# Gated cross-attention layer with linear attention and a ternary feed-forward: 33-column key-value product, and other orders in the opening, the border and the end

## The diff under test

Five parts. (1) The values of a head are stored beside one column of ones, 33 columns in all; the key-value product moves 33 columns, and ScalarE's copy is two instructions, the second of which repeats the denominator 32 times. (2) In the feed-forward, VectorE does the first product of tile i - 1 ahead of the output row, ScalarE does the first silu ahead of rounding h to bf16, and GpSimd's preparation of the next tile waits until VectorE has rounded this one. (3) At the end, the gate products of tile 22 stand after the projection of tile 24, and VectorE's norm of tile 24 among the products of tile 22. (4) At the border of the two phases the products of tiles 1 and 2 stand elsewhere. (5) In the opening, biases, feature maps and mask are loaded by ScalarE's queue in whole rows and turned by TensorE, and the query weights are set up later.

```diff
 # (1)
-    VROW = HD + NH * HD + HD
+    HV = HD + 1
-            vones = sb("vones", [P, NT, VROW])
+            vones = sb("vones", [P, NT, NH * HV])
...
-                        pool.tensor_copy(vones[:, :, 0:HD], mask_of(b, HD)).then_inc(ones_ok, 1)
-                        pool.tensor_copy(vones[:, :, HD + NH * HD:VROW], mask_of(b, HD)).then_inc(ones_ok, 1)
+                        pool.tensor_copy(one_columns(), mask_of(b, NH)).then_inc(ones_ok, 1)
...
-                        nc.scalar.activation(kv_sb[:].rearrange("f p e -> f (p e)"), kv_bank(b)[:], ACT.Copy).then_inc(kv_ok, 1)
+                        src = kv_bank(b)[:, 0:NP * HV].rearrange("f (i w e) -> f i w e", w=2, e=HV)
+                        pairs = [[NP * 2 * HD, P], [4 * HD, NP // 2]]
+                        nc.scalar.activation(bass.AP(kv_sb, 0, pairs + [[3 * HD, 2], [1, HD]]), src[:, :, :, 0:HD], ACT.Copy)
+                        nc.scalar.activation(bass.AP(kv_sb, HD, pairs + [[HD, 2], [1, HD]]),
+                                             src[:, :, :, HD:HV].to_broadcast((P, NP // 2, 2, HD)), ACT.Copy).then_inc(kv_ok, 1)
...
-                                    last = nc.tensor.matmul(
-                                        kv_bank(b)[q * FD:(q + 1) * FD, p * 2 * HD:(p + 1) * 2 * HD].rearrange("f (a e) -> f a e", a=2),
-                                        kmap[0:n, kmap_tile(b, j), (k * KC + c) * FD:(k * KC + c + 1) * FD],
-                                        v_and_ones(j, n, h, ones_first=p % 2), start=(j == 0), stop=(j == NT - 1))
+                                    f0 = (k * KC + c) * FD
+                                    last = nc.tensor.matmul(kv_bank(b)[q * FD:(q + 1) * FD, p * HV:(p + 1) * HV],
+                                                            kmap[0:n, kmap_tile(b, j), f0:f0 + FD], vones[0:n, j, h * HV:(h + 1) * HV],
+                                                            start=(j == 0), stop=(j == NT - 1))
 # (2) GpSimd, ScalarE, VectorE
                         if t + 1 < NTILE:
+                            pool.wait_ge(ln, (t + 1) * LN_STEPS)
                             lo_part(t + 1)
                             x_part(t + 1)
...
+                        silu(i - 1, 0)
+                        if i == 3:
+                            silu(i - 1, 1)
                         h_bf16(i)
-                        silu(i - 1, 0)
+                        if i > 3:
+                            silu(i - 1, 1)
                         base_row(i)
...
                         rounded(i)
-                        if i < NTILE - 1:
-                            out_row(i - 3)
+                        if i > 3 and i < NTILE - 2:
+                            products(i - 1, 0)
+                        out_row(i - 3)
+                        if i < NTILE - 2:
+                            for j in range(1 if i > 3 else 2, JB):
+                                products(i - 1, j)
+                            u_scale(i - 1)
 # (3) VectorE, TensorE
+                    residual_norm(NTILE - 1)
+                    products(NTILE - 3, 0)
+                    weighted(NTILE - 1)
+                    scales(NTILE - 1)
+                    products(NTILE - 3, 1)
+                    rounded(NTILE - 1)
...
-                        gate_values(i - 1)
+                        if i < NTILE - 2:
+                            gate_values(i - 1)
                     project(NTILE - 1)
-                    gate_values(NTILE - 2)
-                    gate_values(NTILE - 1)
+                    for t in range(NTILE - 3, NTILE):
+                        gate_values(t)
 # (5) loads of the opening
+                    for i, n in enumerate(("L0_xattn_bq", "L0_xattn_bk")):
+                        act.dma_start(bias_nat[i * KC:(i + 1) * KC], a[n].rearrange("(c p) -> c p", p=P)).then_inc(small_ld, 16)
+                    for i, n in enumerate(("L0_xattn_Wqf", "L0_xattn_Wkf")):
+                        act.dma_start(fmap_nat[:, i, :], a[n]).then_inc(small_ld, 16)
...
```

More of the change, by code:

```diff
@@ L166, in flamingo_gated_layer @@
             mask_nat = recip[0:B, 0:SK]
-            fmap_nat = attn_sb[0:FD].rearrange("p a c t -> p (a c t)")[:, 0:2 * P].rearrange("p (i d) -> p i d", i=2)
+            fmap_nat = attn_sb[0:FD].rearrange("p a c t -> p (a c t)")[:, 0:2 * HD].rearrange("p (i d) -> p i d", i=2)
+            fmap_4 = attn_sb[0:FD].rearrange("p a c t -> p (a c t)")[:, 3 * P:5 * P].rearrange("p (i d) -> p i d", i=2)
+            bias_nat = attn_sb[0:2 * KC].rearrange("p a c t -> p (a c t)")[:, 2 * HD:2 * HD + P]
             bank = [mem.enter_context(nc.psum_tensor(f"bank{i}", [P, 512], F32)) for i in range(2)]
@@ L193, in flamingo_gated_layer @@
             ATTN_BANKS = (6, 7)
-            small_ld, bv_ld, wq_ld, wv_ld, wo_ld, x_ld = (sem(n) for n in (
-                "small_ld", "bv_ld", "wq_ld", "wv_ld", "wo_ld", "x_ld"))
+            small_ld, bv_ld, gates_ld, wq_ld, wv_ld, wo_ld, x_ld = (sem(n) for n in (
+                "small_ld", "bv_ld", "gates_ld", "wq_ld", "wv_ld", "wo_ld", "x_ld"))
             wk_ld = [sem(f"wk_ld{m}") for m in range(KC)]
@@ L335, in setup_bank, with value_columns, one_columns @@
                 return bank[ATTN_BANKS[n % 2]]
[L337 to L342, removed]
+            SMALL_LOADS = 5
+            def value_columns(j, n):
+                return vones[0:n, j, :].rearrange("p (h e) -> p h e", e=HV)[:, :, 0:HD]
+            def one_columns():
+                return vones[:].rearrange("p j (h e) -> p j h e", e=HV)[:, :, :, HD]
             def kmap_tile(b, j):
@@ L489, in _ @@
                     load_key_weight(3)
[L490 to L495, removed]
                     load_weight("v", wv_ld)
-                    sp.dma_start(bias_col[:, 0, :], a["L0_xattn_bq"].rearrange("(c p) -> p c", p=P),
-                                 allow_slow_non_contiguous=True).then_inc(small_ld, 16)
                     load_weight("q", wq_ld)
                     sp.dma_start(bv_bc[:], a["L0_xattn_bv"].partition_broadcast(P)).then_inc(bv_ld, 16)
-                    sp.dma_start(gates[:, 0:1], a["g_xattn"].partition_broadcast(P)).then_inc(bv_ld, 16)
-                    sp.dma_start(gates[:, 1:2], a["g_ffn"].partition_broadcast(P)).then_inc(bv_ld, 16)
                     load_ctx(0, 1)
+                    sp.dma_start(gates[:, 0:1], a["g_xattn"].partition_broadcast(P)).then_inc(gates_ld, 16)
+                    sp.dma_start(gates[:, 1:2], a["g_ffn"].partition_broadcast(P)).then_inc(gates_ld, 16)
                     def group(g, mode):
@@ L555, in store_tile @@
                         sp.dma_start(out_rows[t * P:(t + 1) * P, :], o_sb[:, t % 2, :]).then_inc(out_st, 16)
-                    for i in range(2, NTILE):
+                    for i in range(2, NTILE - 1):
                         if i == 4:
@@ L563, in _ @@
                         turn_h(i)
-                        if 3 <= i < NTILE - 1:
+                        if i >= 3:
                             store_tile(i - 3)
+                    turn_h(NTILE - 1)
+                    turn_u(NTILE - 3)
                     turn_u(NTILE - 2)
                     store_tile(NTILE - 4)
-                    store_tile(NTILE - 3)
                     turn_u(NTILE - 1)
-                    store_tile(NTILE - 2)
-                    store_tile(NTILE - 1)
+                    for t in range(NTILE - 3, NTILE):
+                        store_tile(t)
                     sp.wait_ge(out_st, 16 * NTILE)
@@ L593, in masked_bias_and_ones @@
                             pool.wait_ge(setup_lo, START_DONE)
-                            pool.wait_ge(bv_ld, 16 * BV_LOADS)
+                            pool.wait_ge(bv_ld, 16)
                         else:
@@ L607, in rstd @@
                                            ).then_inc(rstd_ok, 1)
+                    pool.wait_ge(small_ld, 16 * SMALL_LOADS)
+                    pool.tensor_copy(fmap_4.rearrange("f i (h d) -> f i h d", h=HPC),
+                                     fmap_nat.rearrange("f i (o d) -> f i o d", o=1).to_broadcast((FD, 2, HPC, HD))).then_inc(fmap_ok, 1)
                     pool.wait_ge(zeroed, 2 + 4 * (SKE - SK))
@@ L649, in _, with round_u @@
                     groups(group)
[L651 to L662, removed]
+                    def round_u(t):
+                        pool.wait_ge(us_ok, t + 1)
+                        if t:
+                            pool.wait_ge(uq_ok, 2 * t)
+                        for w in range(2):
+                            half = slice(w * HID // 2, (w + 1) * HID // 2)
+                            pool.tensor_scalar(uround[:, half], u[:, half], us[:, 3:4], ROUND, ALU.mult, ALU.add
+                                               ).then_inc(uround_ok, 1)
+                    for i in range(2, NTILE - 1):
+                        round_u(i - 2)
+                        front(i)
+                    front(NTILE - 1)
+                    for t in range(NTILE - 3, NTILE):
+                        round_u(t)
```

(123 more changed lines are left out.)

9 lines of the change are left out of this document (5 added, 4 removed).

## What the kernel has to compute

```python
# heads: (B, 16, S, 32); x and ctx are float32
q_prime = relu(einsum('bhnd,fd->bhnf', q, Wqf))
k_prime = relu(einsum('bhnd,fd->bhnf', k, Wkf)) * mask
kv = einsum('bhnf,bhne->bhfe', k_prime, v)
out = einsum('bhmf,bhfe->bhme', q_prime, kv) / (einsum('bhmf,bhf->bhm', q_prime, k_prime.sum(tokens)) + 1e-8)
x = x + tanh(g_xattn) * (heads_joined(out) @ Wo.T + bo)          # attention of _layernorm(x) over ctx
h = layernorm(x); h = h * rsqrt(mean(h * h) + eps) * w_norm
value, gate = split(act_quant(h) @ weight_quant(w_gv).T)          # 2048 each
u = value * silu(gate)
x = x + tanh(g_ffn) * (layernorm(x) + act_quant(u) @ weight_quant(w_out).T)
```

## Baseline

| | us |
|---|---|
| time, median of 3 (lowest to highest) | 1289.47 (1288.4 to 1290.92) |
| profiled execution: its own time / its span | 1287.79 / 1286.0 |
| busy over the span: PE, PEld, DVE, ACT, POOL | 1243.1, 978.0, 779.4, 543.0, 258.1 |
| 170 to 900 us (attention): PE, DVE busy of 730 | 730.00, 383.06 |
| 1000 to 1230 us (feed-forward): PE, DVE busy of 230 | 216.94, 203.30 |
| 1250 to 1286 us (the end): PE busy of 36 | 24.83 |

### One profiled run, no edit

The page is one execution under the profiler, slowest core; times in us unless marked ns, Lnnn a source line. Parts: engine busy times, 40 slices in busy tenths (PEclk is TensorE's granted clock), DMA queues, the critical chain, the costliest instruction groups (busy, mean ns, idle before and its releaser), DMA issues.

```text
span 1286.0 us, 29170 instructions
## 1 busy us (share of the span) xinstructions
PE 1243.1 (97%) x12579; PEld 978.0 (76%) x12579; DVE 779.4 (61%) x1326; ACT 543.0 (42%) x926; POOL 258.1 (20%) x239
## 2 busy tenths in 40 slices
PE   7999999999999999999999999999979999999987
PEld 6898989989898998889899888888644454444443
DVE  5155526536662752665375356535698888888884
ACT  4454454534334343433434343343444444444442
POOL 1011102101110110111111011112144334433431
PEclk9999999999999999999999999999999999999999
DMA  6335423332232323223232323252534443444432
GB/s 182 97 109 162 120 65 108 94 89 65 79 99 56 101 71 88 65 84 106 61 88 67 88 68 94 85 155 76 184 88 103 102 112 91 107 109 101 97 72 66
DMA packets 182458, 123.85 MB, mean 96 GB/s; under 512 B 123258, under 2 KB 148378, under 8 KB 182202
## 3 DMA queue, kind: packets, MB, share of 16 engines
q1 hardware_dynamic: 182330, 121.98, 34.7%
HBM read 79.87 MB, written 19.40 MB: 77 GB/s over the span
## 4 chain that ended last, share of the span: by engine, by line
PE 71%; DVE 21%; ACT 4%; issue 2%; DMA 1%; SPq 0%; ACTq 0%; POOL 0%; DVEq 0%
PE m_banks L1214 16%; PE m_banks L1215 15%; PE m_banks L1216 15%; PE bank L1315 7%; PE m_banks L1358 7%; DVE um L1038 4%; DVE u L1034 4%; PE bank L1291 3%; DVE hround L1025 3%; PE m_banks L1447 2%; PE bank L1331 2%; ACT sg L759 2%; DVE h L1014 2%; DVE bn L1000 1%; DVE hs L1015 1%
## 5 line engine op out<-in xcount | busy, mean ns | idle before, releaser
L1214 PE MATMUL m_banks<-ctxT_hi,wkT_hi 128*128 128x362 f32 x512 | 172.4, 337 | 1.7 <-DVE wkT_lo L893 1.2
L785 ACT ACTIVATE kT_qT<-m_banks,bias_col 128x361 f32<-128x361 f32 x128 | 71.9, 564 | 240.0 <-PE m_banks L1216 238.3
L1126 DVE SCALAR_TENSOR_TENSOR vones<-m_banks,maskT,bv_masked 128x512 f32<-128x512 f32 (+1 forms) x96 | 71.9, 749 | 163.8 <-PE m_banks L1216 163.8
L1215 PE MATMUL m_banks<-ctxT_lo,wkT_hi 128*128 128x362 f32 x512 | 168.7, 329 | 0.0
L1216 PE MATMUL m_banks<-ctxT_hi,wkT_lo 128*128 128x362 f32 x512 | 168.3, 329 | 0.0
L913 DVE TENSOR_TENSOR ctxT_lo<-bank,ctxT_hi 128x512 fp32r<-128x512 f32 (+1 forms) x95 | 62.7, 660 | 173.2 <-ACT ctxT_hi L685 173.0
L1214 PE MATMUL m_banks<-wvT_hi,ctxT_hi 128*128 128x512 f32 (+1 forms) x384 | 157.6, 410 | 0.0
L597 POOL TENSOR_TENSOR bv_masked<-bv_bc,maskT 128x1536 f32<-128x1536 f32 x32 | 89.8, 2808 | 326.0 <-DVE vones L1126 320.9
L1216 PE MATMUL m_banks<-wvT_hi,ctxT_lo 128*128 128x512 f32 (+1 forms) x384 | 151.2, 394 | 0.0
L1215 PE MATMUL m_banks<-wvT_lo,ctxT_hi 128*128 128x512 f32 (+1 forms) x384 | 151.2, 394 | 0.0
L1474 PE MATMUL m_banks<-wgvT,hT 128*128 128x512 bf16 x560 | 130.0, 381 | 21.5 <-DVE u L1034 21.5
(11 more groups left out here) (144 smaller groups left out, 2252.0 us busy)
## 6 DMA issues: line engine op xcount, KB each, us to landing
w_stage<-in_L_ffn_w_gv SPq DMA_DIRECT2D x32, 512.0 KB, 4.1
ctx_nat<-in_ctx SPq DMA_DIRECT2D x31, 512.0 KB, 5.0
w_stage<-in_L_ffn_w_out SPq DMA_DIRECT2D x16, 512.0 KB, 4.3
ctx_nat<-in_ctx SPq DMA_DIRECT2D x32, 210.0 KB, 5.3
attn_scratch<-attn_sb SPq DMA_DIRECT2D x32, 200.0 KB, 3.9
attn_in<-attn_scratch SPq DMA_DIRECT2D x25, 256.0 KB, 3.2
x_in<-in_x SPq DMA_DIRECT2D x25, 256.0 KB, 3.8
out_dram<-o_sb SPq DMA_DIRECT2D x25, 256.0 KB, 2.3
```

What stands on the lines that cost most here:

```text
L785: nc.scalar.activation(kT[:, c, :], m_bank(("kt", r, c))[:, 0:SK], ACT.Identity, bias=bias_col[:, 1, c:c + 1]).then_inc(kt_ok, 1)
L1126: nc.vector.scalar_tensor_tensor(vones[0:n, j, HD:HD + NH * HD], m_bank(("v", r, j))[0:n, :], maskT[0:n, j, b:b + 1], bv_masked[0:n, j, :] ...
L1214: nc.tensor.matmul(out_, lh, rh, start=(k == 0), stop=False)
L1215: nc.tensor.matmul(out_, lh, rl, start=False, stop=False)
```

## Timing with the edit

The kernel now needs 0.77% less time.

The kernel after takes 1279.68 us, median of 4 runs (1278.35 to 1281.17), against 1289.52 us before (1288.4 to 1290.92): a ratio of 0.9923, 95% interval 0.9906 to 0.9941. That is 9.8 us less, about half of the 20 us forecast. The profiled execution spans 1276.6 us, 9.4 us less than the 1286.0 us before.

The account below looks back on a forecast made before the run. TensorE was taken to bound the attention (730.00 of 730 us busy) and nearly bound the feed-forward. Gains of 15 + 5 + 2 less 2 at the end gave 20 us, so 1269 us, range 1246 to 1281 us.

Parts of the forecast that it names:

- the repeat of the feed-forward: Feed-forward: without TensorE's 0.82 us wait, the repeat falls from 14.13 to 13.3 us; 0.81 us in each of 19, 15 us.
- the end: At the end, the projection of tile 24 waits for GpSimd with no gate products to fill the gap; adds 2 us.
- the key-value product: Attention: price per instruction and weight load, 31 to 29 ns each; up to 8 us in all, taken as 5 us.
- opening and border: Opening and border of the two phases: gain of 2 us, as TensorE waits there for only a few us.
- the other reading: Key-value product priced by its 64 columns: up to 1.4 us a sequence more goes, 45 us, towards 1230 us; chance 15%.
- The copy in two parts: Attention: the copy in two halves takes 0.7 to 0.8 us in place of 0.60; attend hardly waits.
- the strongest way to a slower kernel: Repeating copy over 1.2 us, attend stalls about 0.5 us in 31 sequences, feed-forward keeps 14.13 us; near 1305 us; slower 0.07.

## Looking back

### Why the prediction was only half right

**What the time came from.** The gain is the repeat of the feed-forward, 14.13 us before and 13.16 after, 16.5 us over the 17 repeats from tile 6 to tile 23. Two edits of the change each suffice for it alone. With GpSimd's wait taken out the kernel took 1276.03 us and the repeat 13.16 us; with the old order of the products put back, and the wait kept, 1280.02 us and 13.16 us; with both undone 1293.3 us and 14.13 us, no measurable difference from the kernel before. The mechanism is the one that was forecast. In each repeat TensorE's last gate product had stood still, 0.82 us by the trace, for VectorE's first product of that tile. The wait brings this product forward by 1.08 us, since the rounding of h takes 0.49 us and not 1.57 once GpSimd is quiet; the order brings it forward by the 0.74 us of the output row and by a silu that ScalarE does earlier. The gains do not add up, because TensorE's own work then sets the repeat: it is busy 230.00 of 230 us from 980 to 1210 us in the kernel after. The Trainium skill says in "SBUF — State Buffer", section "Who interferes with whom", that VectorE in some of its modes and GpSimd lock each other out of a port for a whole instruction; the trace agrees in kind, 1.57 us beside GpSimd's addition and 0.49 us without.

**The size of this term.** The prediction took 0.81 us from each of 19 repeats, the idle time that the trace showed, 15 us in all; it was 0.97 us. The bracketed time runs from the modelled end of the products before, and that end lies behind the point at which the next could have started: sixteen matrix products of the gate are followed by the next after 3.45 us when nothing waits (1227.07 to 1230.52 in the kernel after) and after 4.43 us in the kernel before (1235.18 to 1239.61), 0.98 us later, where the bracket says 0.82.

**The step that failed most: the end, forecast at +2 us, was +7.6 us.** The prediction saw that the projection of tile 24 would wait for GpSimd with no gate products in between, and put a round number on it instead of adding up the rows. From the norm of tile 23 to the last gate product TensorE waited 10.0 us in the kernel after (3.83 us for GpSimd's low part, then 2.19, 2.29 and 1.65 us for VectorE) and 6.0 us before. VectorE had itself waited, ahead of the first of the three, 1.98 us for a silu of ScalarE, which the new order puts behind the norm of tile 24, and ahead of each of the other two 2.30 us for GpSimd's rounding of u, with no norm left to do meanwhile. A further 3 us went to TensorE's clock: it was granted 0.66 from 1220 to 1225 us, behind the first wait, and 0.70 from 1240 to 1245 us, and the projection took 4.45 us in place of 2.96, sixteen matrix products of the gate 5.0 in place of 3.5. With the old end put back and all else of the change kept, the kernel took 1268.7 us, 11.0 us less than with the change whole, and its end 52.3 us against 62.2. Beside the same faster repeat, the new end thus costs 9.9 us, where 2 were forecast. With GpSimd's wait alone taken out of the change, the kernel took 1276.03 us and its end 55.6 us, 6.6 less; 1.7 us of that is the last sixteen products, which ran at full clock in that one execution (3.63 in place of 5.31 us). So about 4.9 of the 9.9 us come from a GpSimd that may not prepare the projection early, and about 5 from the new order alone.

Of the 10.6 us between the 20 forecast and the 9.4 measured in the profiled executions, the end makes up 5.6, the key-value product and the rest of the attention 3.8, opening and border 2.8; the repeat gave 1.5 more than forecast.

**The key-value product, forecast at 5 us, gave 1 us.** The prediction was right that 33 in place of 64 moving columns would save little, and the 45 us of the other reading did not come: 96 products take 2.99 us in place of 3.02. But it took the 29 ns of the attention's products for a price per instruction and weight load, and expected the key-value products to fall to it; they stayed at 31.1 ns. With 32 in place of 64 weight columns, half of the features left out, and the same instructions and moving columns, they fell to 17.9 ns. So 29 ns is no floor, and the price of these products goes with their weight columns or with the output rows that come with them, which the run does not separate. What sets the 29 ns of the attention's products was not tested. The Trainium skill, "TensorE: Matmul & The Clock Gate", section "LDWEIGHTS (loading the stationary operand)", has the load time go by the number of columns, P / 1.2 ns, and not by the rows. The trace agrees on the difference: the records of the loads shrank from 138 to 110 ns in the median, 28 ns for 32 columns fewer, where the page's formula gives 27. From one product to the next only 13.2 ns went, half of it; the products use two halves of the array in turn, and that two loads run side by side would fit, but no run shows it.

**The opening and the border, forecast at 2 us of gain, gave none:** the opening took 1.1 us more and the border 0.3 us less. All six executions with the new opening reached the mapped keys of the second sequence after 64.3 to 66.5 us, the one before after 63.39; what costs this was not followed. At the border TensorE waits 1.91 and 3.60 us for GpSimd's low part, where it had waited for VectorE's products before; all its waits there from 930 to 960 us add up to 6.5 us in both kernels.

**The copy in two parts** takes 0.66 us, a little less than the 0.7 to 0.8 us forecast, and the attention does not wait for it, as forecast; the strongest way to a slower kernel did not come about.

### What to carry to other kernels

When an engine is made to wait in a steady loop, look up what hides that wait, and whether it is still there where the loop ends: the same wait on GpSimd that costs nothing in the repeat, 13.16 us with it and without, costs about 4.9 us at the end, where the filler work was moved away. Price an end or a border by adding up each engine's chain from the rows, as for the loop, rather than with an allowance. Before narrowing the moving side of a short matrix product, compare products with other numbers of weight columns; where the weight side sets the pace, fewer moving columns give next to nothing (3.02 to 2.99 us here).

### What the runs showed of the hardware

TensorE's granted clock fell to the lower of its two levels, 1.2 in place of 2.4 GHz, behind waits of about 3.8 us at the end: 0.50 from 1222 to 1224 us in the kernel after, and 0.50 from 1225 to 1230 us in the one with the old order of the products and GpSimd's wait kept. Behind a wait of 2.06 us at the same place, in the kernel without GpSimd's wait, it stayed at 1.00. It is not the one wait alone. Behind waits of 2.29 and 2.30 us at the same later place of the end, one execution was granted 0.70 (kernel after) and another 1.00 (without GpSimd's wait). At the border, with the same waits of 1.91 and 3.6 us, one was granted 1.00 (old end put back) and another 0.89 to 0.96 (kernel after). In the kernel before, the wait of 3.19 us at the end was followed by 1.00.

How long VectorE takes can depend on its neighbour: the same rounding of 128x512 elements took 0.49 us, or 1.57 us while GpSimd prepared the next tile with an addition of 1.26 us.
